# Sums of squares on DVE instead of Pool, and b2 as a column constant of the batch norm, in a graph layer with two norms

**Profile.** One profiled execution on the slowest core, in us unless ns is written; L12 is line 12 of the kernel. 1 busy time (PEld: TensorE's weight loads), 2 busy tenths in 40 slices (PEclk: granted clock), 3 DMA queues, 4 the chain that ended last, 5 costly groups with the idle time before them and its releaser, 6 DMA issues.

```text
span 912.8 us, 20144 instructions
## 1 busy us (share of the span) xinstructions
PE 743.8 (81%) x3747; PEld 556.3 (61%) x3748; DVE 657.9 (72%) x1227; ACT 369.4 (40%) x739; POOL 504.9 (55%) x583
## 2 busy tenths in 40 slices
PE   2299999999999999989888898766479730898995
PEld 1187888888888888877677686654169400222231
DVE  6257777677777777858877777664384499789887
ACT  2134544544545545444454444323243100444555
POOL 1345454555556656667567577767752599465200
PEclk8589999999999999989999989778578775789998
DMA  4564665665566746667676767778830300999896
GB/s 154 139 140 115 161 158 147 155 157 150 130 160 144 178 111 142 148 151 155 144 156 136 156 150 147 163 161 184 192 73 3 116 0 11 367 393 407 302 324 246
DMA packets 82213, 151.17 MB, mean 166 GB/s; under 512 B 8384, under 2 KB 8542, under 8 KB 82190
## 3 DMA queue, kind: packets, MB, share of 16 engines
q0 software_dynamic: 19296, 35.14, 24.8%
q1 hardware_dynamic: 39886, 74.58, 24.3%
q10 hardware_dynamic: 23008, 41.23, 14.5%
HBM read 122.05 MB, written 28.87 MB: 165 GB/s over the span
## 4 chain that ended last, share of the span: by engine, by line
issue 25%; PE 22%; DVE 13%; DMA 11%; POOLq 11%; POOL 10%; ACT 3%; ACTq 2%; DVEq 1%; SPq 1%
PE ps_o L749 11%; PE ps_z L739 6%; POOL idx L475 6%; POOLq L283 6%; DMA out_dram<-u_out 5%; DMA x_in<-in_x_dram 4%; POOL acc L490 3%; DVE stats L1065 3%; POOLq L475 3%; DVE zT_lo L935 2%; PE ps_turn L726 2%; DVE u_out L1058 2%; DMA mess<-in_x_dram,idx 2%; ACTq L283 2%; DVE x_in L925 1%
## 5 line engine op out<-in xcount | busy, mean ns | idle before, releaser
L479 POOL DMA_INDIRECT mess<-in_x_dram,idx x134 | 228.1, 1702 | 78.5 <-issue 73.6
L475 POOL COPY idx<-src_col 128x1 int32 x134 | 85.5, 638 | 167.6 <-DVE onehot L910 96.8
L935 DVE TENSOR_TENSOR zT_lo<-z_full,zT_hi 128x256 fp32r<-128x256 f32 (+1 forms) x160 | 81.5, 523 | 112.1 <-ACT zT_hi L595 112.1
L594 ACT ACTIVATE z_full<-ps_z,b_col 128x256 f32<-128x256 f32 (+1 forms) x160 | 75.3, 471 | 203.8 <-PE ps_z L739 178.6
L908 DVE SCALAR_TENSOR_TENSOR m_lo<-mess,m_hi 128x512 fp32r<-128x512 f32 x134 | 105.8, 789 | 70.1 <-ACT m_hi L571 69.8
L490 POOL TENSOR_TENSOR acc<-acc,sq 128x512 f32<-128x512 f32 (+1 forms) x79 | 118.4, 1498 | 57.3 <-ACT sq L601 54.1
L571 ACT ACTIVATE m_hi<-mess 128x512 fp32r<-128x512 f32 x134 | 83.6, 633 | 163.7 <-DMA mess<-in_x_dram,idx 147.3
L749 PE MATMUL ps_o<-w_hi,zT_hi 128*128 128x512 f32 x316 | 130.8, 414 | 4.2 <-DVE zT_lo L935 4.2
L716 PE MATMUL ps_sum<-m_hi,onehot 128*128 128x512 f32 x134 | 66.3, 495 | 80.8 <-DVE onehot L910 80.2
L749 PE MATMUL ps_o<-w_hi,zT_lo 128*128 128x512 f32 x316 | 124.3, 393 | 0.0
L749 PE MATMUL ps_o<-w_lo,zT_hi 128*128 128x512 f32 x316 | 124.2, 393 | 0.0
(11 more groups left out here) (159 smaller groups left out, 1188.0 us busy)
## 6 DMA issues: line engine op xcount, KB each, us to landing
mess<-in_edge_attr_dram SPq DMA_DIRECT2D x134, 256.0 KB, 2.7
x_in<-in_x_dram ACTq DMA_DIRECT2D x39, 512.0 KB
x_tail<-in_x_dram ACTq DMA_DIRECT2D x39, 512.0 KB, 5.4
out_dram<-u_out SPq DMA_DIRECT2D x39, 512.0 KB, 5.1
h_spilled<-store SPq DMA_DIRECT2D x16, 512.0 KB
store<-h_spilled SPq DMA_DIRECT2D x16, 512.0 KB, 8.2
mess<-in_x_dram,idx POOLq DMA_INDIRECT x134, 5.4
store<-in_L_gnn_W_dram SPq DMA_DIRECT2D x2, 1024.0 KB, 7.8
```

Source lines behind the costliest of these rows:

```text
L475: nc.gpsimd.tensor_copy(idx[s][:], src_col[:, bass.ds(col, 1)]).then_inc(idx_copied, 1)
L479: nc.gpsimd.indirect_dma_start(out=mess[:, s, :], out_offset=None, in_=x, in_offset=bass.IndirectOffsetOnAxis(ap=idx[s][:, 0:1], axis=0), ...
L594: nc.scalar.activation(z_full[:, f % 2, 0:cols], ps_z[f % 2][:, 0:cols], ACT.Relu, bias=b1_col[:, f:f + 1])
L935: v.tensor_tensor(zT_lo[:, f, 0:cols], z_full[:, f % 2, 0:cols], zT_hi[:, f, 0:cols].bitcast(F32), ALU.subtract).then_inc(z_done, 1)
```

**Timings so far.**

| what | before |
|---|---|
| time, median of 3 runs | 917.45 us (915.0 to 917.6) |
| span of the profiled execution | 912.8 us |
| PE busy | 743.8 us (81%) |
| DVE busy | 657.9 us (72%) |
| ACT busy | 369.4 us (40%) |
| POOL busy | 504.9 us (55%) |

**Reference program.**

```python
# x: 10000 x 512, E = 10000 edges, dst sorted and denser at low rows
msg = relu(x[src] + edge_attr)
agg = segment_sum(msg, dst, num_segments=10000)
h = x + agg
h = relu(h @ W1 + b1) @ W2 + b2
h = x + h
mean = h.mean(axis=0); var = h.var(axis=0)          # batch norm over the rows
h = (h - mean) * rsqrt(var + 1e-5) * gamma + beta
return layernorm(x + h)                              # over each row's 512 columns
```

**Modification.** Pool's square adds go to DVE, where a pair's two adds stand behind the next pair's column sums. The b2 row is no longer added to x; b2 is loaded as a column and enters the batch mean that the offset uses. The variance does not depend on it.

```diff
-            def add_up(n, a, slot, rows):          # on Pool
-                pool.wait_ge(sq_done, n + 1)
-                pool.wait_ge(acc_done, n + 2)
-                nc.gpsimd.tensor_tensor(acc2[0:rows, :], acc2[0:rows, :], sq[0:rows, a, :], ALU.add).then_inc(acc_done, 1)
...
-            def body(i, slot_before):
-                if slot_before is not None:
-                    for a in range(2):
-                        add_up(2 * i - 2 + a, a, slot_before + a, P)
-                gathers(i + 3)
...
+            with pool.Fori(3, PAIRS) as p:
+                gathers(p)
+            gathers(PAIRS)
...
-            def add_b2(slot, tiles, rows):         # on DVE
-                for a in range(tiles):
-                    xa = pick(x_in, slot, rows)[:, a, :]
-                    last = v.tensor_tensor(xa, xa, b2_all[0:rows, :], ALU.add)
-                last.then_inc(xb_done, 1)
...
             def make_h2(n, a, i, slot, xslot, rows):
                 dve.wait_ge(o_ready, n + 1)
-                dve.wait_ge(xb_done, i + 1)
...
+            def add_square(n, a, rows):            # on DVE
+                dve.wait_ge(sq_done, n + 1)
+                dve.wait_ge(acc_done, n + 2)
+                v.tensor_tensor(acc2[0:rows, :], acc2[0:rows, :], sq[0:rows, a, :], ALU.add).then_inc(acc_done, 1)
...
                 for a in range(2):
                     add_up(2 * i + a, slot + a, P)
-                add_b2((i + 1) % 2, 2, P)
+                if not (isinstance(i, int) and i == 0):
+                    for a in range(2):
+                        add_square(2 * i - 2 + a, a, P)
...
             bn(v.tensor_scalar(bn_mean[:], ps_z[0][:, 0:2 * KB], 1.0 / N, None, ALU.mult))
+            bn(v.tensor_tensor(bn_mean_b2[:], bn_mean[:, 0:KB], b2_col[:], ALU.add))
...
-            bn(v.tensor_tensor(bn_ms[:], bn_mean[:, 0:KB], bn_scale[:], ALU.mult))
-            bn(v.tensor_tensor(bn_offset[:], beta_col[:], bn_ms[:], ALU.subtract))
+            bn(v.tensor_tensor(bn_ms[:], bn_mean_b2[:], bn_scale[:], ALU.mult))
+            bn(v.tensor_tensor(bn_b2_scaled[:], b2_col[:], bn_scale[:], ALU.mult))
+            bn(v.tensor_tensor(bn_shift[:], beta_col[:], bn_ms[:], ALU.subtract))
+            bn(v.tensor_tensor(bn_offset[:], bn_shift[:], bn_b2_scaled[:], ALU.add))
```

More of the change, by code:

```diff
@@ L98, in gnn_resnorm @@
         beta_col = sb("beta_col", [P, KB])
+        b2_col = sb("b2_col", [P, KB])
         main = ExitStack()
@@ L118, in gnn_resnorm @@
         sq = sbm("sq", [P, 2, D])
-        b2_all = sbm("b2_all", [P, D])
         w_raw = store[:, 0:2 * KB, :].rearrange("p (i k) d -> p i k d", i=2)
@@ L183, in gnn_resnorm @@
         bn_offset = sbt("bn_offset", [P, KB])
+        bn_mean_b2 = sbt("bn_mean_b2", [P, KB])
+        bn_b2_scaled = sbt("bn_b2_scaled", [P, KB])
+        bn_shift = sbt("bn_shift", [P, KB])
         root_of_one = sbt("root_of_one", [P, 1])
@@ L229, in gnn_resnorm @@
         o_ready = sem("o_ready")
-        xb_done = sem("xb_done")
         sums_done = sem("sums_done")
@@ L241, in gnn_resnorm @@
         s_bn_act = sem("s_bn_act")
-        BN_DONE = 11
+        BN_DONE = 14
         xt_landed = [sem(f"xt_landed{s}") for s in range(TRING)]
@@ L484, in gathers @@
                     by_turn(pool, g, gather)
-            def add_up(n, a, slot, rows):
-                pool.wait_ge(sq_done, n + 1)
-                pool.wait_ge(acc_done, n + 2)
-                nc.gpsimd.tensor_tensor(acc2[0:rows, :], acc2[0:rows, :], sq[0:rows, a, :], ALU.add).then_inc(acc_done, 1)
-            pool.sem_inc(acc_done, 2)
             pool.wait_ge(s_table, 1)
@@ L543, in _ @@
             act.dma_start(b1_col[:], b1.rearrange("(k p) -> p k", p=P), allow_slow_non_contiguous=True).then_inc(s_bias, 16)
-            act.dma_start(b2_all[:], b2.rearrange("(o d) -> o d", o=1).broadcast_to([P, D])).then_inc(s_bias, 16)
+            act.dma_start(b2_col[:], b2.rearrange("(k p) -> p k", p=P), allow_slow_non_contiguous=True).then_inc(s_bias, 16)
             act.dma_start(gamma_col[:], gamma.rearrange("(k p) -> p k", p=P), allow_slow_non_contiguous=True).then_inc(s_bias, 16)
@@ L652, in _ @@
             nc.scalar.activation(root_of_one[:], ones[:, 0:1], ACT.Sqrt)
-            act.wait_ge(s_bn, 3)
+            act.wait_ge(s_bn, 4)
             nc.scalar.activation(bn_std[:], bn_var[:], ACT.Sqrt, bias=eps_bn[:]).then_inc(s_bn_act, 1)
@@ L777, in _ @@
             t.then_inc(s_tot, 1)
-            for w, made in enumerate((6, 9)):
+            for w, made in enumerate((7, 12)):
                 pe.wait_ge(s_bn, made)
@@ L804, in _ @@
             dve.sem_inc(acc1_done, 1)
+            dve.sem_inc(acc_done, 2)
             dve.sem_inc(h_done, 2)
@@ L956, in _ @@
             m_parts(rounds(dve, 1))
-            dve.wait_ge(s_bias, 64)
-            add_b2(0, 2, P)
+            dve.wait_ge(s_acc0, 1)
             def body(i, slot):
@@ L974, in body @@
                     add_up(2 * i + a, slot + a, P)
-                add_b2((i + 1) % 2, 2, P)
-            with dve.Fori(0, KEPT) as i:
+                if not (isinstance(i, int) and i == 0):
+                    for a in range(2):
+                        add_square(2 * i - 2 + a, a, P)
+            body(0, 0)
+            with dve.Fori(1, KEPT) as i:
                 body(i, 2 * i)
@@ L987, in _ @@
             make_h2(2 * i + 1, 1, i, 2 * KEPT + 1, i % 2, P)
-            add_b2(PAIRS % 2, 1, REST)
             for a in range(2):
                 add_up(2 * i + a, 2 * KEPT + a, P)
+            for a in range(2):
+                add_square(2 * i - 2 + a, a, P)
             for f in range(KB):
@@ L993, in _ @@
             make_h2(TILES - 1, 0, PAIRS, 2 * KEPT + 2, PAIRS % 2, REST)
+            for a in range(2):
+                add_square(2 * i + a, a, P)
             add_up(TILES - 1, 2 * KEPT + 2, REST)
+            add_square(TILES - 1, 0, REST)
             dve.wait_ge(o_ready, TILES)
-            dve.wait_ge(acc_done, TILES + 2)
             v.memset(eps_bn[:], BN_EPS)
```

**Estimate beforehand.** TensorE was taken to bound the loop up to about 360 us, then the gathers that Pool prepares. Gains of 15 us on the path, 6 us at the heaviest tiles and 3 us of collisions made 24 us: 893 us, range 878 to 908.

**Outcome.** New time over old: 0.9429, so faster.

| | before | after |
|---|---|---|
| time, median | 917.53 us (915.0 to 918.68) | 864.7 us (863.95 to 868.45) |
| ratio after to before | | 0.9429, 95% interval 0.9403 to 0.9454 |
| span of the profiled execution | 912.8 us | 863.1 us |
| POOL busy | 504.9 us | 397.6 us |
| DVE busy | 657.9 us | 600.9 us |

Unexpected too: DVE, which was handed as many adds as it lost, is busy 57 us less.

What follows compares the result with a forecast made beforehand.

Steps and rivals of the forecast that it cites:

- 11.2% of the chain of waits from 400 to 470 us: Pool's square adds' share of that chain; applied to the 180 us from 360 to 540 us it gave 20 us, 15 kept.
- three adds between the gathers of the heaviest tiles: Where the two heaviest tiles are gathered, few pairs end; three adds at about 2 us each would give 6 us.
- The limit set by TensorE: From 360 to 540 us, TensorE has only some 5 us in 50 to give, so 15 of 20 us were kept.
- The collisions in the first 360 us: In the stretch that TensorE bounds, fewer collisions would give perhaps 3 us.
- The forecast named the collision at onehot: DVE's onehot takes 471 ns in the mean, 280 ns alone, up to 2.21 us beside a Pool add; the change ends this.
- Taking b2 off the rows: On DVE, 79 b2 adds of 685 ns give way to 79 adds of 699 ns: 55 against 51 us, sum hardly grows.
- The end of the loop: It waits for Pool's last add; DVE's is shorter by 0.6 us, which three more batch-norm instructions take back.
- The rival way to slower: DVE's four adds ahead of the next zT_lo add 0.2 us to 39 pairs, 8 us: 925 us; slower by over 0.3%: 0.05.

**Why the prediction was too small.**

The direction was right and the cause only in part; the gain was 52.8 us where 24 us were forecast.

**The main cause.** Pool prepared the gathers that feed the matmuls, and the squares' adds did two things to it, both now gone. They took 34 to 35 us by their own time on Pool and by slowing DVE: with the adds gone but Pool still waiting for ScalarE's squares, the kernel took 883.02 us (ratio 0.9614). And the wait for the squares took 17 to 19 us more by keeping Pool from running ahead: with that wait gone but two adds a pair still on Pool, it took 900.83 us (0.9796). Both gone make 864.7 us (0.9429). Each of these prices is known to some 4 us.

**The step that failed: the look-ahead had no term.** The forecast read Pool's adds at 11.2% of the chain of waits from 400 to 470 us, took that share of the 180 us from 360 to 540 us, kept 15 of the 20 us, and added 6 us for three adds between the gathers of the heaviest tiles. So it counted only time that Pool gets back inside those stretches. The size of that was sound: over the pairs that the gathers pace, from message step 58 to step 130 (a step is one indirect gather), the adds measured 24.3 us of 277.3 us, 2.0 us a pair, against these 21 us. What it left out is the state in which Pool enters. Before, a gather was issued 10.5 to 11.6 us ahead of its use in the early pairs; after, 46.9 us ahead at step 38. The early pairs take TensorE 13.2 us and Pool 10.9 us. Once nothing ties the one to the other, Pool stores the difference, up to a full ring of eight message buffers, and spends it when the pairs have four steps and it is the slower one. At step 58 the lead was 27.1 us; with the adds gone and only the wait kept it was 10.8 us, and the kernel took 18 us longer. The clue stood in the row of the square adds before the change: 54.1 us of idle time in front of them, released by ScalarE's squares. The forecast gave it no price, but it was a wait in the middle of the order that the gathers also stand in.

**The limit set by TensorE was read too low.** Of 20 us the forecast kept 15, because TensorE was busy for 45.79 of 50 us and seemed to have only 5 us to give. After, it ran 324 matmuls from 410 to 460 us instead of 268, 21% more, with 9% more busy time, at a granted clock of 1.00 in both. So busy time hid the room that the count of matmuls shows.

**The collisions in the first 360 us were forecast at 3 us and are about 13 us.** In the kernel that had its squares added on DVE and kept only the wait, DVE begins message step 58 at 379.2 us instead of 392.0 us. Its gathers had the same short lead of 10 us, so the lead is not the reason. Pairs 0 to 20 took 275.0 us before and 272.7 us with two adds a pair on a tile that nobody waits for. They took 264.5 us with the adds gone and the wait kept, and 262.1 us with Pool held by register loads, which touch no large tile. So Pool's adds slow these pairs, and its occupation does not. Of DVE's instructions it is zT_lo, the low part of the first layer's output, that was stretched there: from pair 0 to pair 20 it took 600 ns before and 424 ns with the adds gone, 14 us less over its 80 instructions, while m_lo, the low part of a message, stayed at 682 ns and was stretched only in the later pairs (over the whole kernel zT_lo fell from 523 to 418 ns and m_lo from 789 to 686 ns). TensorE stood idle for 3.7 us in front of the matmuls that need zT_lo, and for 0.2 us without the adds. That the rest of the 10.5 us by which these pairs got shorter also goes through zT_lo is argued and not shown; 2.5 us more of TensorE's idle time stood ahead of the transposes of h, which waits at times for the load of x.

The forecast named the collision at onehot (471 to 292 ns; up to 2.37 us in one case, where it read 2.21) and missed it at zT_lo. The Trainium skill says in SBUF — State Buffer, "Who interferes with whom", that a DVE instruction with two inputs in SBUF contends with a GpSimd (Pool) instruction that reads SBUF, and one with at most one SBUF input outside the two-port modes does not. The traces agree for zT_lo and m_lo, with two inputs in SBUF, which shrank, and for h, with one input in PSUM, which stayed at 683 and 686 ns. Onehot, with one such input, shrank as well; by that page only a two-port mode would explain it, and no run here shows whether it ran in one. Its 280 ns for 128 columns stand nearly in line with zT_lo's 424 ns for 256 and m_lo's 682 ns for 512, which speaks against such a mode but does not test it. The Trainium skill's Perfetto Trace Analysis, "Optimizing Scalar/DVE Operations", says that moving work between these two engines might not help, as they share a port. Here it did: the same add takes 1498 ns on Pool and 689 ns on DVE, and the move alone, with b2 still added to every row, gave 870.94 us (0.9476).

**Taking b2 off the rows was rightly given nothing.** Alone it gave 915.67 us, a ratio of 0.9975 (0.9947 to 1.0004); 41 of DVE's 51 us of adds turned into idle time ahead of zT_lo.

**The end of the loop was forecast as even and lost 4 us.** ScalarE's last squares now wait for DVE's square adds and stand ahead of the activations of the last 16 rows; TensorE waits 2.05 us, and the granted clock falls earlier in the work: 0.80 in the first half of the stretch and 0.52 in the second, where 0.5 is 1.2 GHz, against 0.78 and 0.64 before. The stretch took 15.2 us instead of 11.5. With those squares placed behind the activations it took 11.4 us. The whole time was 865.45 us (ratio 0.937 to 0.95), too loose to show it.

**The rival way to slower did not come.** It had DVE's four adds in a row ahead of zT_lo holding each pair, for 925 us. With b2 still added to x, six in a row, 76.1 us of idle time were left ahead of zT_lo.

In sum: 24 us of Pool's time where it sets the pace, 13 us of collisions before that and 17 to 19 us of look-ahead, less 4 us at the end, make 50 to 52 us of the 52.8 us. The first two are read from the traces of two kernels, the third from measured times.

**What to carry to other kernels.**

An engine that issues gathers must not wait, between two of them, for a result of the stage that they feed. The wait costs next to nothing where it stands (pairs 0 to 20 took 264.5 us with it and 263.4 us without) and takes away the lead that a later, heavier stretch would live on. So read the lead (from a transfer's issue to its use) along the whole kernel, and compare it with the depth of its ring, before the share of a chain in one stretch is taken as the gain. And when work leaves Pool, look at every DVE instruction with two SBUF inputs, stretch by stretch, and not only at the one that shows the longest stretched record.

**What the runs showed of the hardware.**

- Four register loads a pair on Pool, which start 0.63 us apart, gave back four fifths of what the change brought: 908.51 us against 864.7 us. Each pair's gathers already had such loads in front of them, 3.9 us from the last add to the next gather's first instruction.
- A Pool add of 128x512 took 1.5 us and stretched some of its neighbours on DVE, and only some. In the kernel before, 19 onehot instructions ran beside such an add, and all 19 took more than 15% over their usual 280 ns, one of them 2.37 us; of 115 others one did. Eight of h, with one input in PSUM, ran beside an add, and none took longer.
- With two adds a pair on a tile that nobody waits for, DVE's column-sum add went from 687 to 827 ns; with register loads in their place it stayed at 687 ns.
